# Layer 0 attention: inverse chunk sums in two half-precision parts for the spreading matmuls, and another order of work within a slot

## The diff under test

The inverse is split by VectorE into a half-precision leading part and a half-precision rest, and each spreading matmul becomes two half-precision ones that accumulate. To keep the parts in range the chunk sums are scaled by 1/64 and the spreading rows by 1/64, so that the product is the same. The two constant matrices are scaled once, ahead of the loop. In the loops of all four engines some calls change places.

```diff
-        row_chunks = sb("row_chunks", [P, 4, P])
+        row_chunks = sb("row_chunks", [P, 4, P], F16)
         zinv = sb("zinv", [P, P])
+        zinv_hi = sb("zinv_hi", [P, P], F16)
+        zinv_lo = sb("zinv_lo", [P, P], F16)
...
             for h in range(-4, SLOTS):
+                if h >= 0:
+                    sum_units(h, 1)
                 if 0 <= h + 3 < SLOTS:
                     q_rest(h + 3)
                 if h >= 0:
-                    sum_units(h, 1)
                     sum_units(h, 2)
...
                     max_rows(h + 1)
+                if here:
+                    exps(h, 0)
+                    exps(h, 1)
                 if 0 <= h + 3 < SLOTS:
                     q_leading(h + 3)
                 if here:
-                    exps(h, 0)
-                    exps(h, 1)
                     exps(h, 2)
                     exps(h, 3)
-                    exps(h, 4)
-                    exps(h, 5)
-                if shared_of(h) is not None:
-                    copy_shared(h)
                 if h % 2 == 0 and pair_left(h) is not None:
                     output(pair_left(h))
                 if here:
+                    exps(h, 4)
+                    exps(h, 5)
+                if pair_asked(h) is not None:
+                    whole_queries(pair_asked(h))
+                if shared_of(h) is not None:
+                    copy_shared(h)
+                if here:
                     exps(h, 6)
                     exps(h, 7)
-                if pair_asked(h) is not None:
-                    whole_queries(pair_asked(h))
...
                 nc.vector.reciprocal(zinv[:], z_ps).then_inc(zinv_ready, 1)
+                dve.wait_ge(zinv_ready, h + 1)
+                nc.vector.tensor_copy(zinv_hi[:], zinv[:]).then_inc(zhi_ready, 1)
+                dve.wait_ge(zhi_ready, h + 1)
+                nc.vector.tensor_tensor(zinv_lo[:], zinv[:], zinv_hi[:], ALU.subtract).then_inc(zlo_ready, 1)
...
                     normalize(h - 2, 2)
-                    normalize(h - 2, 3)
                 if more:
                     maxima(h + 2, 1)
+                if later:
+                    normalize(h - 2, 3)
                 if late:
                     invert(h - 1)
...
             def spread_inverse(h):
 
-                pe.wait_ge(zinv_ready, h + 1)
+                pe.wait_ge(zlo_ready, h + 1)
                 if h:
                     pe.wait_ge(p_ready, h * 4)
                 for j in range(4):
-                    last = nc.tensor.matmul(ps[:, 5, j * P:(j + 1) * P], row_chunks[:, j, :], zinv[:], start=True, stop=True)
+                    dst = ps[:, 5, j * P:(j + 1) * P]
+                    nc.tensor.matmul(dst, row_chunks[:, j, :], zinv_hi[:], start=True, stop=False)
+                    last = nc.tensor.matmul(dst, row_chunks[:, j, :], zinv_lo[:], start=False, stop=True)
                 last.then_inc(zb_psum, 1)
...
+                if 0 <= h + 1 < SLOTS:
+                    turn_maxima(h + 1)
                 if here:
                     turned_scores(h, 0)
                     turned_scores(h, 1)
-                if 0 <= h + 1 < SLOTS:
-                    turn_maxima(h + 1)
                 if more:
                     scores(h + 2, 1)
                 quarter(h, 0)
                 quarter(h, 1)
-                quarter(h, 2)
+                if more:
+                    scores(h + 2, 2)
                 if late:
                     sum_chunks(h - 1)
-                if more:
-                    scores(h + 2, 2)
+                quarter(h, 2)
                 if here:
                     turned_scores(h, 2)
                     turned_scores(h, 3)
...
                 if shared_of(h) is not None:
                     project_shared(h)
+                if pair_asked(h) is not None:
+                    queries(h)
                 if h % 2 and pair_left(h) is not None:
                     project_output(pair_left(h))
-                if pair_asked(h) is not None:
-                    queries(h)
```

More of the change, by code:

```diff
@@ L38, in gated_layers @@
     F16_MAX = 65504.0
+    SPREAD = 64.0
     names = [("q", w_q), ("k", w_k), ("v", w_v), ("o", w_o), ("qkv", w_qkv), ("o1", w_o1)]
@@ L140, in gated_layers @@
         s_psum, s_max, mt_psum, mt_ready = named("s_psum", "s_max", "mt_psum", "mt_ready")
-        st_psum, e_ready, sum_step, sum_ready, z_psum, zinv_ready, zb_psum, p_ready = named(
-            "st_psum", "e_ready", "sum_step", "sum_ready", "z_psum", "zinv_ready", "zb_psum", "p_ready")
+        st_psum, e_ready, sum_step, sum_ready, z_psum, zinv_ready, zhi_ready, zlo_ready, zb_psum, p_ready = named(
+            "st_psum", "e_ready", "sum_step", "sum_ready", "z_psum", "zinv_ready", "zhi_ready", "zlo_ready", "zb_psum",
+            "p_ready")
         pv_psum, o_ready, y_psum, prod_ready, x_ready = named(
@@ L733, in _ @@
             for i in range(2):
-                nc.vector.tensor_reduce(chunk_rows[:, i * 16:(i + 1) * 16], ident[:].rearrange("p (c r) -> p c r", c=16), AX,
-                                        ALU.add)
+                do(nc.vector.tensor_reduce(chunk_rows[:, i * 16:(i + 1) * 16], ident[:].rearrange("p (c r) -> p c r", c=16), AX,
+                                        ALU.add))
+                do(nc.vector.tensor_scalar(chunk_rows[:, i * 16:(i + 1) * 16], chunk_rows[:, i * 16:(i + 1) * 16], 1.0 / SPREAD, None, ALU.mult))
             for j in range(4):
-                last = nc.vector.tensor_copy(row_chunks[:, j, :].rearrange("p (c r) -> p c r", c=16),
-                                             wide(ident[:, 32 * j:32 * j + 16], P // 16))
+                last = nc.vector.tensor_scalar(row_chunks[:, j, :].rearrange("p (c r) -> p c r", c=16),
+                                               wide(ident[:, 32 * j:32 * j + 16], P // 16), 1.0 / SPREAD, None, ALU.mult)
             for i in range(2):
```

## What the kernel has to compute

```python
scores = jnp.einsum('bhqd,bhckd->bhcqk', q, kc) * scale
w = jax.nn.softmax(scores.astype(jnp.float32), axis=-1).astype(q.dtype)
chunk_out = jnp.einsum('bhcqk,bhckd->bhcqd', w, vc)
sum_w = w.sum(axis=-1, keepdims=True)
combined = (chunk_out * sum_w).sum(axis=2)
total = sum_w.sum(axis=2)
out = combined / (total + 1e-09)
```

## Where the time went without the edit

| | before |
|---|---|
| time, median of 3 runs (lowest to highest) | 2787.23 us (2784.73 to 2787.56) |
| the profiled execution's own time, its span | 2786.5 us, 2784.7 us |
| TensorE busy, share of the span | 2567.8 us, 92% |
| VectorE busy | 2209.6 us, 79% |
| ScalarE busy | 1802.4 us, 65% |
| GpSimd busy | 1630.2 us, 59% |
| chain that ended last, by engine | TensorE 81%, VectorE 9%, ScalarE 5% |

### Profiler output for the unedited kernel

How to read it: one execution, slowest core, us unless ns; L and a number is a source line. 1 busy time by engine, 2 the same in 40 slices (tenths; PEclk the granted TensorE clock), 3 DMA queues, 4 the chain that set the end, 5 groups by cost and what they waited for, 6 DMA issues and landing times.

```text
span 2784.7 us, 46937 instructions
## 1 busy us (share of the span) xinstructions
PE 2567.8 (92%) x15792; PEld 1210.0 (43%) x15792; DVE 2209.6 (79%) x2547; ACT 1802.4 (65%) x3539; POOL 1630.2 (59%) x1412
## 2 busy tenths in 40 slices
PE   4969999999999999999999994999996889998987
PEld 2624434444344444444444433677772334343433
DVE  6058899898998989998989977588885777777775
ACT  4356666666666666676666643788884666666664
POOL 1048898888988888988888870000000544545455
PEclk9969999999999999999999996899996999999999
DMA  4000000000000000000000002000000000000000
GB/s 95 1 0 1 1 1 1 1 1 1 1 1 1 1 1 1 1 1 1 1 1 1 1 1 68 1 0 0 0 1 0 1 1 9 1 9 1 8 1 8
DMA packets 25312, 15.89 MB, mean 6 GB/s; under 512 B 7820, under 2 KB 23200, under 8 KB 25120
## 3 DMA queue, kind: packets, MB, share of 16 engines
q1 hardware_dynamic: 25120, 13.43, 1.8%
HBM read 11.33 MB, written 2.10 MB: 5 GB/s over the span
## 4 chain that ended last, share of the span: by engine, by line
PE 81%; DVE 9%; ACT 5%; issue 3%; POOL 1%; ACTq 0%; DVEq 0%; POOLq 0%
PE ps L1249 17%; PE ps L1214 8%; PE ps L1215 7%; PE ps L1191 6%; PE ps L1237 4%; PE ps L1478 4%; PE ps L1177 2%; PE ps L1370 2%; PE ps L1372 2%; PE ps L1371 2%; PE ps L1356 2%; PE ps L1358 2%; PE ps L1357 2%; PE ps L1266 2%; DVE negm L989 2%
## 5 line engine op out<-in xcount | busy, mean ns | idle before, releaser
L393 POOL TENSOR_TENSOR att_t<-att_t,big 128x512 f32<-128x512 f32 x768 | 987.0, 1285 | 115.9 <-ACT big L545 8.8
L545 ACT ACTIVATE big<-ps 128x512 f32<-128x512 f32 x1024 | 556.4, 595 | 293.4 <-PE ps L1215 290.2
L823 DVE TENSOR_REDUCE negm<-ps 128x16 f32<-128x1024 f32 x512 | 617.4, 1206 | 41.9 <-PE ps L1192 40.7
L837 DVE TENSOR_TENSOR big<-big,ps 128x1024 f32<-128x1024 f32 x512 | 610.4, 1214 | 31.5 <-PE ps L1237 30.6
L1249 PE MATMUL ps<-big 128*64 128x512 f32 x2048 | 496.7, 606 | 1.4 <-DVE big L837 1.4
L1214 PE MATMUL ps<-qhi,kst 128*128 128x512 f16 x1024 | 393.0, 384 | 3.7 <-ACT big L545 3.6
L1215 PE MATMUL ps<-q,kst 128*128 128x512 f16 x1024 | 390.4, 381 | 0.0
L434 POOL TENSOR_TENSOR att_t<-att_t,big 128x512 f32<-128x512 f32 (+3 forms) x256 | 232.7, 934 | 167.2 <-ACT big L673 166.1
L673 ACT ACTIVATE big<-ps 128x512 f32<-128x512 f32 (+3 forms) x384 | 178.8, 490 | 170.0 <-PE ps L1465 100.3
L382 POOL TENSOR_TENSOR q<-big,qhi 64x512 f16<-64x512 f32 x128 | 147.7, 1154 | 191.0 <-ACT qhi L527 190.5
L989 DVE TENSOR_REDUCE negm<-ps 128x1 f32<-128x128 f32 (+7 forms) x256 | 189.6, 753 | 81.1 <-PE ps L1441 76.7
(11 more groups left out here) (233 smaller groups left out, 4809.1 us busy)
## 6 DMA issues: line engine op xcount, KB each, us to landing
x_sb<-in_L_attn_hidden_states SPq DMA_DIRECT2D x4, 512.0 KB, 6.1
big<-in_L_ffn_W SPq DMA_DIRECT2D x8, 256.0 KB
big<-in_L_ffn_w SPq DMA_DIRECT2D x1, 2048.0 KB, 8.3
out_x<-x_sb SPq DMA_DIRECT2D x4, 512.0 KB, 3.3
big<-in_L_attn_Wqkv SPq DMA_DIRECT2D x1, 768.0 KB, 7.6
big<-in_L_attn_w_q SPq DMA_DIRECT2D x1, 512.0 KB, 7.2
big<-in_L_attn_w_o SPq DMA_DIRECT2D x1, 512.0 KB, 5.4
vcur<-in_positions SPq DMA_DIRECT2D x2, 256.0 KB, 3.8
```

Source lines behind the costliest of these rows:

```text
L393: last = nc.gpsimd.tensor_tensor(w, e[:, 0] if u == 1 else w, e[:, u], ALU.add)
L545: nc.scalar.activation(weights_of(h)[:, u, :], ps[:, 2 + u % 2, :], ACT.Exp).then_inc(e_ready, 1)
L823: nc.vector.tensor_reduce(negm[h % 2][:, t, 0:16], s_ps.rearrange("p (u c r) -> p c u r", u=U, c=NCH), mybir.AxisListType.XY, ALU.max, neg ...
L837: nc.vector.tensor_tensor(e, e, ps[:, 5, :].unsqueeze(1).to_broadcast([P, 2, BANK]), ALU.mult).then_inc(p_ready, 1)
```

## Expected

TensorE was taken to set the pace in attention. Over 128 slots the gain was 38 us if slots are rigid, up to 64 us if they share slack; 45 us was taken, giving 2742 us, range 2720 to 2775.

## On the chip

Run time went up by 1.1%.

The changed kernel is slower: 2818.05 us median of 4 runs (2816.67 to 2818.78), against 2787.28 us for the kernel before in the same comparison. The ratio is 1.0112, with a 95% interval from 1.0094 to 1.0129.

The account below looks back on a forecast made before the run.

Parts of the forecast that it names:

- The saving on TensorE: Attention slots: eight half-precision spreading matmuls, about 0.44 us, replace four full-precision ones of 0.95 us; about 0.5 us saved a slot.
- The price on VectorE: Per attention slot, a 128x128 copy and a subtraction at 0.2 us each raise VectorE from 10.64 to about 11.05 us.
- No new wait to stand out: Around the inversion: a quarter of the products, about 0.9 us more TensorE work, hides its greater length.
- The new order's own price: Reordered calls in the attention slots: counted only as cover for the inversion, about 0.9 us, with no cost entered.
- Which slots could give: Query-projecting slots, 11.15 us, give 0.1 us, held by VectorE near 11.05; the longer slots between give the full 0.5 us.
- The way to the other side: Attention slots: new operations at 0.35 us each, chunk sums waiting on GpSimd, about 0.1 us more a slot; 2800 us; slower 0.09.

## Looking back

### Why the prediction was wrong

The forecast was 2742 us, a gain of 45 us; the measured time was 2818.05 us, a loss of 31 us.

**The main cause.** The copy of the inverse to half precision, an instruction on VectorE from SBUF, where the named tiles lie, to SBUF, does not proceed while GpSimd is in an instruction. It took 0.23 us where GpSimd stood between instructions or was at the end of one, and mostly about 0.9 us where it was further inside one, 2.12 us at the longest; 72 of the 128 copies were held, and 71 of these ended 0.08 to 0.09 us after that GpSimd instruction did. The subtraction behind it, with two operands in SBUF, was held for over 2 us in three slots. When only the place of the inverse was changed, from SBUF to PSUM, where TensorE had put the sums, so that the same two instructions read it there (with TensorE's waits moved to fit; below, the kernel that reads from PSUM), both took 0.291 us, VectorE spent 43.9 us less in them, and the kernel took 2772.9 us in place of 2818.05. These 45.2 us are more than the whole loss. The Trainium skill states this in "SBUF — State Buffer", section "Who interferes with whom": a copy or cast in a two-port mode contends with GpSimd for a shared pair of ports, as does an operation with two SBUF inputs with a GpSimd instruction that reads SBUF, and the later one is blocked fully. The traces agree, with 0.92 us against 0.23 us, and with 0.291 us for operands in PSUM; which mode the copy ran in, no run here shows.

**The saving on TensorE: right.** The forecast put the spreading at 0.44 us for eight half-precision matmuls in place of 0.95 us. In the chain of waits of the kernel that reads from PSUM, where TensorE isn't kept waiting there, the eight (L1251 and L1252) follow one another at 0.06 us, from 950.24 to 950.68 us:

```profile
950.24 0.06 PE ps L1251
...
950.63 0.06 PE ps L1252
950.68 0.22 PE ps L1227
```

**The price on VectorE: the step that failed.** The forecast sized the copy and the subtraction by their width, "an estimated 0.2 us each, 0.4 us for the two". Undisturbed they take 0.23 + 0.29 = 0.52 us, an error that would have been small. In the kernel they took 0.93 us a slot, since the copy's wait for GpSimd was left out. The trace of the kernel before had the sign. An addition on VectorE with both operands in SBUF (L847) took 0.69 us in seven of its eight executions, and 1.28 us in the one that began well inside a GpSimd sum; GpSimd was busy 262.44 us in 300. From VectorE's timeline of the kernel before:

```profile
1151.50 0.69 DVE L847 TENSOR_TENSOR x_sb<-x_sb,vbd 128x512 f32<-128x512 f32 x1
...
1523.68 1.28 DVE L847 TENSOR_TENSOR x_sb<-x_sb,vbd 128x512 f32<-128x512 f32 x1
```

**"No new wait to stand out": wrong, through the hold alone.** TensorE's matmuls stood still for 31.1 us of the run until the subtraction had ended. In the kernel before they had waited 1.1 us for the inverse, and with the inverse read from PSUM they wait 1.3 us for the subtraction. So the new order does cover an inversion that is not held, as the forecast said. The wait in the kernel before:

```profile
L1237 PE MATMUL ps<-zinv,row_chunks 128*128 128x128 f32 x1024 | 144.7, 285 | 1.3 <-DVE zinv L831 1.1
```

**The new order's own price: the second step that failed.** The new order of the calls is needed as a cover: with the split in the order of before, the kernel took 2844.12 us, and 2818.05 us in the new one. But the forecast put its price at nothing, and the order alone, with the old arithmetic, took 2807.49 us, 21.8 us more than before. TensorE pays chiefly for products cut in two pieces (2.88 us in place of 2.73); turning the maxima right behind them costs a net 0.05 us a slot.

**Which slots could give: the amounts about right, the engine wrong.** The forecast let the shorter slots give 0.1 us, held at 11.05 us by VectorE, and the longer ones 0.5 us. From the order alone to the kernel that reads from PSUM the shorter ones went from 11.29 to 11.10 us at the median and the longer ones from 12.19 to 11.79 us, 0.19 and 0.40 us. That 11.10 us lies so near 11.05 is luck. VectorE was busy 10.60 us of such a slot (961.04 to 972.13 us): the forecast had added up records of about 1.21 us, but successive ones start 1.13 us apart. The chain of waits of the kernel that reads from PSUM puts the slot on GpSimd:

```profile
960.61 0.36 PE ps L1240 x8
960.97 1.01 PE ps L1264 x4
961.98 0.32 PE ps L1227
...
970.31 1.28 POOL att_t L397
...
971.64 0.43 PE ps L1240 x8
```

From one summing of chunks (L1240) to the next, 960.61 to 971.64 us (11.03 us), the chain passes through a quarter of products (L1264), a turned score (L1227), its exponential, and the sums of GpSimd (L397), one behind the other. A quarter of products now stands between the summing and the score that the sums wait for. Against the kernel before, the shorter slots went from 11.16 to 11.10 us only. GpSimd's place on the chain is therefore no sign of the hold: it has 21% of the chain of this kernel, the fastest of all, and 12% in the changed one.

**The sum.** From 2785.7 us: the order alone adds 21.8 us (measured), half precision with its two instructions unhindered takes off 34.6 us (2807.49 to 2772.90), and the holds add 45.2 us. The forecast of 45 us had no term for the first and none for the last. (The terms hold for the new order; in the old one, the split without holds makes the kernel slower, 2814.79 us, since the inversion is uncovered.) With the holds gone, the gain against the kernel before is 12.8 us, not 45.

**The way to the other side** that the forecast named, 2800 us, had the two new instructions at 0.35 us each, waiting on one another, and chunk sums waiting on GpSimd. Its 0.70 us for the two lie nearer to the 0.93 us measured than the forecast's 0.4, but the mechanism was another: VectorE waited on GpSimd without a semaphore.

### What to carry to other kernels

Before a copy or a two-operand instruction with SBUF inputs is put on VectorE, look how busy GpSimd is in that stretch: such an instruction is to be priced with the rest of a GpSimd instruction on top, and reading the operand from PSUM can avoid it (here the copy took 0.29 us in every slot, in place of 0.23 us free and about 0.9 us held). A spread between shortest and median of one instruction of one shape is the sign to look for, since no wait shows it. A reordering that hides a longer step has a price of its own, and it is worth a run by itself.

### What the runs showed of the hardware

The hold is not always over with one GpSimd instruction. The subtraction that began at 403.23 us met a GpSimd instruction that ended at 404.22 us, yet ended only at 405.59 us, when the GpSimd instruction behind it, the first of the two shown, was over too:

```profile
403.04 1.18 POOL L386 TENSOR_TENSOR q<-big,qhi 64x512 f16<-64x512 f32 x1
404.17 2.68 POOL L397 TENSOR_TENSOR att_t<-att_t,big 128x512 f32<-128x512 f32 x2
```

That fence is GpSimd's timeline of the changed kernel. VectorE had stood waiting since 403.23 us and did not get its turn between the two. The copy just before it did get one: it began at 402.42 us inside the GpSimd sum before the first instruction shown, and ended at 403.20 us, although GpSimd's next instruction had followed without a gap. What decides between the two is not shown.

The hold works in both directions. In the kernel before, VectorE's scaling for the convolution began at 336.33 us, 0.05 us before the end of a GpSimd sum, and took its 0.81 us; the GpSimd sum that began at 336.52 us took 1.75 us, against 1.27 us at the median. In the changed kernel the same scaling began 1.04 us before the end of a GpSimd sum and took 1.59 us itself.

The same copy from PSUM costs 0.291 us, against 0.226 us from SBUF at its shortest: 0.065 us bought freedom from a hold that was mostly about 0.7 us. The formula of the Trainium skill, "VectorE: DVE Perf Modes", section "The TRN2 errata — SBUF-src ops pay a fixed extra latency per instruction", (N + 151)/0.96 ns for a full-precision two-tensor operation, would make an estimated 0.291 us for 128 elements. The subtraction, which writes half precision, took 0.291 us at its shortest and agrees.
